# First attention of a macaron transformer block pair: three bfloat16 parts on 96 and 128 rows against two float16 parts on 32-row tiles

## The diff under test

Queries and keys are split in two float16 parts instead of three bfloat16 parts. The three products of parts (high with high, high with low, low with high) stack to 24 rows for a head, and two more rows carry the two parts of the row maximum. Each of a group's four heads has its own 32 partitions, in the tiles `Q4` and `K4` that hold all eight groups, so all groups are loaded ahead at once. The scores of the second pass are made and read two heads at a time, in two pairs of PSUM banks instead of four single banks. For a unit, the scores of all four heads come first, then the bands of all four, then the value products; one tile of the first pass is put behind the scores of each two heads and the rest behind the value products. In groups 1 to 7 the first pass goes through the heads two by two. The number of early tiles of group 0 grows from 14 to 16 pairs.

```diff
-QK_ROWS = 72
+QK_ROWS = 3 * D0
-        KT3 = z("KT3", [P, 3, GH, S], BF16)
-        QT0 = z("QT0", [P, GH, S], BF16)
+        K4 = z("K4", [P, NG, S], F16)
+        Q4 = z("Q4", [P, NG, S], F16)
-        LOOK1 += [(g, h, k) for g in range(1, NG) for lo, hi in ((0, 4), (4, N1)) for h in range(GH) for k in range(lo, hi)]
+        LOOK1 += [(g, h, k) for g in range(1, NG) for lo, hi in ((0, 4), (4, N1))
+                  for h0 in range(0, GH, 2) for k in range(lo, hi) for h in (h0, h0 + 1)]
+        PART_OF_ROW = ((0, 1, 0), (0, 0, 1))
+        SCORE_ROWS = QK_ROWS + 2
+        def head_rows(tile, g, h, rows, lo, n):
+            return tile[32 * h:32 * h + rows, g, lo:lo + n]
-        SCORE_BANKS = (2, 3, 4, 6)
-        FIRST_TILES = first2[4]
-        def score_bank(i2):
-            return bank[SCORE_BANKS[2 + i2 % 2 if i2 < FIRST_TILES else i2 % 4]]
+        FIRST_TILES = 2 * 4
+        def score_pair(i2):
+            return pair[2 if i2 < FIRST_TILES else 1 + i2 % 2]
-        RING_BANKS = (0, 1, 5)
+        RING_BANKS = (0, 1, 6)
-        M_OPS = 6
+        M_OPS = 4
...
             maxima_rows(0, 0)
-            load_group(1)
+            load_heads(1, 2, slice(0, S), qk_in[1])
+            load_heads(2, NG, slice(0, S), qk_in[2])
...
# look1
-                pe.matmul(ring_bank(use)[:, 0:nj], queries(g)[0:ROWS, h, P * ib:P * (ib + 1)], KT3[0:ROWS, g % 3, h, j0:j0 + nj],
+                pe.matmul(ring_bank(use)[:, 0:nj], head_rows(Q4, g, h, QK_ROWS, P * ib, P), head_rows(K4, g, h, QK_ROWS, j0, nj),
...
# look2(g, u, p): the waits for the exponentials, then the products
-                else:
-                    pe.wait_ge(s["s2_exp"], i2 - 3)
+                elif i2 <= FIRST_TILES + 1:
+                    pe.wait_ge(s["s2_exp"], min(i2, FIRST_TILES))
+                else:
+                    pe.wait_ge(s["s2_exp"], i2 - 1)
-                for j, h in enumerate(score_tiles(u)[k]):
-                    ins = pe.matmul(score_bank(i2)[:, ni * j:ni * (j + 1)], KT3[:, g % 3, h, P * jb:P * (jb + 1)],
-                                    queries(g)[:, h, i0:i0 + ni], start=(j == 0), stop=True, skip_group_check=True)
+                for j in range(2):
+                    h = 2 * p + j
+                    ins = pe.matmul(score_pair(i2)[:, HALF * j:HALF * j + ni], head_rows(K4, g, h, SCORE_ROWS, P * jb, P),
+                                    head_rows(Q4, g, h, SCORE_ROWS, i0, ni), start=True, stop=True, skip_group_check=True)
...
# attention on TensorE
-                        tiles = len(score_tiles(u))
-                        for k in range(tiles):
-                            look2(g, u, k)
-                            for i in ahead[k - 1:k] if k else []:
+                        for p in range(2):
+                            look2(g, u, p)
+                            for i in ahead[p:p + 1]:
                                 look1(i)
-                        look2_bands(g, u)
+                        for p in range(2):
+                            look2_bands(g, u, p)
                         values(NU * g + u - 1)
-                        for i in ahead[tiles - 1:]:
+                        for i in ahead[2:]:
                             look1(i)
...
# ScalarE: the middle part of the split is gone, as are VectorE's rest(u) and two of its six operations for the maxima
-                    for u in (2 * half, 2 * half + 1):
-                        act.wait_ge(s["p_r1"], u + 1)
-                        copy(parts[:, u, 1, :, :], rt[:, u, :, :]).then_inc(s["p_mid"], 1)
```

More of the change, by code:

```diff
@@ L37 @@
 BIG = float(2.0 ** 100)
-TWO_ONES = struct.unpack("f", struct.pack("I", 0x3F803F80))[0]
+TWO_ONES = struct.unpack("f", struct.pack("I", 0x3C003C00))[0]
 LOWEST = -3.0e38
@@ L177, in build @@
         identb = keep("identb", [P, P], BF16)
+        identh = keep("identh", [P, P], F16)
         flipb = keep("flipb", [ROWS, STRIP_ROWS], BF16)
@@ L241, in build @@
         z = Zone(zone_z)
-        MT3 = z("MT3", [3 * GH, 2, S], BF16)
+        MTR = z("MTR", [2 * GH, 2, HALF], F16)
+        z.at = zone_z + 4096
         oS = z("oS", [P, S], F32)
         zone_kt = z.at
-        KT3 = z("KT3", [P, 3, GH, S], BF16)
-        QT0 = z("QT0", [P, GH, S], BF16)
+        K4 = z("K4", [P, NG, S], F16)
+        Q4 = z("Q4", [P, NG, S], F16)
         zone_v = z.at
@@ L256, in build @@
         stripT = z("stripT", [ROWS, 2, GH, STRIP], BF16)
-        M3 = z("M3", [P, TB, GH, 3], BF16)
-        mt = [z(f"mt{i}", [P, TB, GH], F32) for i in range(3)]
+        M2 = z("M2", [P, TB, GH, 2], F16)
+        mt = [z(f"mt{i}", [P, TB, GH], F32) for i in range(2)]
         EO = z("EO", [P, 2, TB, GH], F32)
@@ L279, in build @@
         rs = z("rs", [P, 2, HALF], F32)
-        parts = z("parts", [P, 4, 3, 2, HALF], BF16)
+        parts = z("parts", [P, 4, 2, 2, HALF], F16)
         assert z.at <= 229344, z.at
-        z = Zone(ln_zone)
-        QT2 = z("QT2", [P, 2, GH, S], BF16)
-        assert z.at <= ln_zone + 16384
         wa_raw = Zone(zone_z)("wa_raw", [P, KT, 4 * D], F32)
-        z = Zone(zone_kt + 2 * GH * S)
+        z = Zone(ln_zone + 8192)
         WQK = z("WQK", [P, 2, KT, 2, D], F16)
         WV = z("WV", [P, 2, KT, D], F16)
-        assert z.at <= zone_kt + 6 * GH * S
+        assert z.at <= ln_zone + 16384
         rope = Zone(zone_v)("rope", [P, 2, S], F32)
-        qk_dram = nc.dram_tensor("qk_dram", (2, 3, D0, H0, S), BF16, kind="Internal").ap()
-        def queries(g):
-            return QT2[:, g % 3 - 1, :, :] if g % 3 else QT0[:, :, :]
+        qk_dram = nc.dram_tensor("qk_dram", (2, 3, D0, H0, S), F16, kind="Internal").ap()
+        PART_OF_ROW = ((0, 1, 0), (0, 0, 1))
+        SCORE_ROWS = QK_ROWS + 2
+        def head_rows(tile, g, h, rows, lo, n):
+            return tile[32 * h:32 * h + rows, g, lo:lo + n]
         EXP_BLOCKS, PT_BLOCKS = 18, 24
@@ L317, in build @@
                      "ln_veps ln_rstd ln_xn ln_tr ln_hi ln_lo x_new gate up silu h hhi hlo down ot yt sq sqa rs rms_v "
-                     "rms_r wa_in wa_hi wa_lo rope_in qk_mm v_mm rt1 rt2 p_hi p_r1 p_mid p_lo p_lo_d pads v9 vst m_tr m_ev s1 s1_max m_ops "
+                     "rms_r wa_in wa_hi wa_lo rope_in qk_mm v_mm rt1 rt2 p_hi p_lo_d pads v9 vst m_tr m_ev s1 s1_max m_ops "
                      "eo s2 seq_in seq_ops seq_out s2_exp pv acc_ev otr on wo_mm den quant_in q_out q_in q_sums q_signs q_abs_ q_ops q_tr q_ev w1_hi "
@@ L344, in build @@
         AT_SUMS, AT_BACK, AT_ADD, AT_STATS, AT_APPLY, AT_TURN = MT + 3, MT + 4, MT + 4, MT + 5, MT + 6, MT + 7
-        OUT_BANKS = [5, 0, 2, 3]
+        OUT_BANKS = [6, 0, 2, 3]
         QUANT_AT = {5: (0, 1), 6: (2,), 7: (3,), 8: (4,), 9: (5,)}
@@ L412, in unit_columns @@
             return i0, HALF * (half + 1) - i0
[L414 to L421, removed]
+        N2 = 2 * NU
+        LEAD, LEAD_FIRST, EARLY_PAIRS = 0, 6, 16
         PER_UNIT = [[0, 0, 0, 0, 6, 6, 6, 6, 5, 5, 4, 4]]
@@ L441, in band_of, with at_s2 @@
             return min(2 * P - at, ni), at
-        def at_s2(g, u, k):
-            return N2 * g + first2[u] + k
-        SCORE_BANKS = (2, 3, 4, 6)
-        FIRST_TILES = first2[4]
-        def score_bank(i2):
-            return bank[SCORE_BANKS[2 + i2 % 2 if i2 < FIRST_TILES else i2 % 4]]
+        def at_s2(g, u, p):
+            return N2 * g + 2 * u + p
+        FIRST_TILES = 2 * 4
+        def score_pair(i2):
+            return pair[2 if i2 < FIRST_TILES else 1 + i2 % 2]
         def pair_of(n):
@@ L668, in write_part, with load_heads @@
                 side, half = UNITS[u]
[L669 to L693, removed]
+                for a in range(3):
+                    if PART_OF_ROW[side][a] == q:
+                        dst = qk_dram[side, a, :, :, HALF * half:HALF * (half + 1)].rearrange("(b d) h t -> (d h) b t", b=2)
+                        sp.dma_start(dst, parts[:, u, q, :, :]).then_inc(qk_out[half], 16)
+            def load_heads(first, last, cols, done):
+                for h in range(GH):
+                    for side, tile in enumerate((Q4, K4)):
+                        src = qk_dram[side, :, :, GH * first + h:GH * (last - 1) + h + 1:GH, cols].rearrange("a j g t -> (a j) g t")
+                        sp.dma_start(tile[32 * h:32 * h + QK_ROWS, first:last, cols], src).then_inc(done, 16)
             def quant_load(c):
@@ L713, in maxima_rows @@
                 for h in range(GH):
-                    sp.dma_start(queries(g)[ROWS:ROWS + 3, h, HALF * half:HALF * (half + 1)], MT3[3 * h:3 * h + 3, half, 0:HALF]).then_inc(m_in[half], 16)
+                    sp.dma_start(Q4[32 * h + QK_ROWS:32 * h + SCORE_ROWS, g, HALF * half:HALF * (half + 1)], MTR[2 * h:2 * h + 2, half, :]).then_inc(m_in[half], 16)
             strips_second(0)
@@ L719, in _ @@
                 strip_first(GH + h)
-            sp.wait_ge(s["pads"], 2)
+            sp.wait_ge(s["pads"], 1)
             for half in range(2):
-                for q, done in enumerate(("p_hi", "p_mid")):
```

(128 more changed lines are left out.)

## What the kernel has to compute

```python
q = _apply_rope((x @ Wq.T).reshape(B, S, H, D), cos, sin)   # H = 32, D = 8, S = 1024
k = _apply_rope((x @ Wk.T).reshape(B, S, H, D), cos, sin)
scores = jnp.einsum('bhid,bhjd->bhij', q, k) * scale
bias = jnp.where(in_band, learnable_bias[:, jnp.clip(diag, 0, 127)], 0.0)
scores = jnp.where(causal, scores + bias, -jnp.inf)
m = jnp.maximum(jnp.max(scores, axis=-1), off)
p = jnp.exp(scores - m[..., None])
denom = jnp.sum(p, axis=-1) + jnp.exp(off - m)
out = jnp.einsum('bhij,bhjd->bhid', p, v) / denom[..., None]
out = out @ Wo.T
```

## Baseline

| | |
|---|---|
| time, median of 3 runs | 956.77 us (956.31 to 956.84) |
| the profiled execution: time, span | 957.63 us, 955.6 us |
| granted TensorE clock, mean | 0.987 |
| TensorE busy | 876.2 us (92%) |
| VectorE busy | 731.0 us (76%) |
| ScalarE busy | 601.4 us (63%) |
| GpSimd busy | 173.4 us (18%) |
| DMA, mean rate | 79 GB/s |

### Its profile

The page is one execution under the profiler, slowest core; times in us unless marked ns, Lnnn a source line. Parts: engine busy times, 40 slices in busy tenths (PEclk is TensorE's granted clock), DMA queues, the critical chain, the costliest instruction groups (busy, mean ns, idle before and its releaser), DMA issues. The chain is left out here.

```text
span 955.6 us, 19582 instructions
## 1 busy us (share of the span) xinstructions
PE 876.2 (92%) x7334; PEld 465.2 (49%) x7334; DVE 731.0 (76%) x1675; ACT 601.4 (63%) x1230; POOL 173.4 (18%) x131
## 2 busy tenths in 40 slices
PE   3999889999999999999998887899999999998797
PEld 2344433344344334345544443566666666665444
DVE  7857877788888888735457876699899899898655
ACT  5534323566666667674635645798888888887264
POOL 4010130023432451400002530000000000000154
PEclk9999979999999999999999999899999999999999
DMA  5020342542552451011210100578878777777101
GB/s 122 1 89 3 109 120 51 96 71 61 107 94 57 92 97 42 13 68 47 88 45 0 45 1 1 97 140 123 139 128 147 126 142 131 135 137 133 24 1 45
DMA packets 176918, 75.60 MB, mean 79 GB/s; under 512 B 154648, under 2 KB 172744, under 8 KB 175304
## 3 DMA queue, kind: packets, MB, share of 16 engines
q1 hardware_dynamic: 176824, 74.36, 39.2%
HBM read 30.53 MB, written 5.85 MB: 38 GB/s over the span
## 5 line engine op out<-in xcount | busy, mean ns | idle before, releaser
L1025 ACT ACTIVATE PT<-bank 128x512 f32<-128x512 f32 (+2 forms) x320 | 154.4, 559 | 101.5 <-PE bank L1436 81.6
L1927 DVE CUSTOM_DVE_ANT_0 bank<-bank,stripS 128x128 f32<-128x128 f32 (+1 forms) x224 | 130.0, 605 | 28.0 <-PE bank L1360 27.0
L1631 PE MATMUL pair<-KH,QH 128*128 128x512 f16 (+3 forms) x576 | 116.1, 329 | 10.3 <-ACT P L1106 8.8
L1674 PE MATMUL bank<-PT,VH 128*128 128x128 f16 x1728 | 118.4, 220 | 3.5 <-DMA PT<-PS 3.4
L1674 PEld LDWEIGHTS bank<-PT,VH 128*128 128x128 f16 x1728 | 104.9, 99 | 20.7 <-DMA PT<-PS 4.9
L2091 DVE SCALAR_TENSOR_TENSOR PS<-P,rec,PS 128x1024 f16<-128x1024 f32 (+7 forms) x128 | 103.6, 810 | 13.8 <-ACT PS L1126 10.2
L1360 PE MATMUL bank<-KT,QT 96*128 96x512 bf16 (+2 forms) x336 | 103.0, 331 | 10.4 <-DVE MX L1927 8.5
L782 POOL TENSOR_TENSOR rstd<-veps,mhalf 128x4 f32<-128x4 f32 x12 | 12.3, 1022 | 518.5 <-DVE veps L1781 518.5
L1126 ACT ACTIVATE PS<-P,rec 128x1024 f16<-128x1024 f32 (+7 forms) x128 | 98.0, 766 | 7.2 <-DMA PT<-PS 3.6
L2066 DVE TENSOR_REDUCE mx<-pair 128x1 f32<-128x1024 f32 (+7 forms) x128 | 96.2, 752 | 7.4 <-PE pair L1633 5.4
L1417 PE MATMUL bank<-QT,KT 128*128 128x512 bf16 (+3 forms) x384 | 96.8, 327 | 3.0 <-ACT PT L1025 2.1
(11 more groups left out here) (186 smaller groups left out, 1623.7 us busy)
## 6 DMA issues: line engine op xcount, KB each, us to landing
KT<-qk_dram SPq DMA_DIRECT2D x21, 192.0 KB
stripS<-band_rows SPq DMA_DIRECT2D x28, 128.0 KB, 2.1
qk_dram<-parts SPq DMA_DIRECT2D x12, 256.0 KB, 2.2
stripT<-seq_dram SPq DMA_DIRECT2D x27, 88.0 KB, 8.4
q_raw<-w_gu SPq DMA_DIRECT2D x4, 512.0 KB, 10.5
w_raw<-w_dense SPq DMA_DIRECT2D x2, 1024.0 KB, 6.8
w_raw<-w_q SPq DMA_DIRECT2D x2, 1024.0 KB, 4.8
PT<-PS SPq DMA_TRANSPOSE x128, 3.7
```

The source lines that it names most:

```text
L1025: act.activation(PT[:, n % 4, hs[0]:hs[-1] + 1, 0:ni], src, ACT.Exp).then_inc(s["s2_exp"], 1)
L1631: ins = pe.matmul(out, QH1[:, h % 2, l, P * ib:P * (ib + 1)], KH1[:, r, h // (H1 // GR), HALF * c:HALF * c + nj], start=(i == 0), stop=(i ...
L1674: ins = pe.matmul(to, VH1[:, l, jb, DH * grp:DH * (grp + 1)], turned_block(m, r, jb), start=(jb == 0 and i == 0), stop=(jb == nb - 1 and i ...
L1927: dve.tensor_tensor_reduce(out, out, stripS[:, h, HALF - nj:HALF], 1.0, LOWEST, ALU.add, ALU.max, mx).then_inc(s["s1_max"], 1)
```

## Timing with the edit

The kernel now needs 3.8% more time.

The kernel takes 1001.21 us (median of 4 runs, 991.63 to 1009.37) against 956.81 us before. The ratio is 1.0375, with a 95% interval of 1.0345 to 1.0404. Two of the four runs took 1008 and 1009 us and are left out of the ratio; the profiled execution is one of them (1008.26 us, span 1006.4 us, mean granted clock 0.893), and the two others took 991.6 and 994.2 us with the same kind of loss, at a clock of 0.91.

What follows compares the result with a forecast made beforehand. The prediction took TensorE to bound the first attention's steady stretch, with VectorE next. Taking 3.2 us off each of eight groups, 25.6 us in all, from 956.81 us gave 931 us, range 913 to 950.

Steps and rivals of the forecast that it cites:

- What bounds the stage: First attention's steady stretch: TensorE bounds it, busy 37.4 of 40 us (94%), with VectorE next at 34.5 (86%).
- VectorE's floor: First attention, once TensorE no longer bounds: VectorE's 29.5 us a group, less about 0.7, gives a floor near 28.8.
- Products on different row tiles overlap: First attention's score products: neighbouring heads run together in the array; pairs alone take up to 9 us off a group.
- TensorE's work falls, so the stage gets shorter: First attention: TensorE no longer bounds, so a head group loses 3.2 us, down to 31.0; eight groups give 25.6 us.
- The exchange of scores with ScalarE: First attention: the TensorE-ScalarE exchange stays, with two buffers of two heads instead of four of one; no separate price.
- What was left at zero: Shorter split of queries and keys ahead of the stage, and one large load of six groups: zero effect.
- The way to the other side: First attention: row tiles do not overlap, each of 96 units waits 0.15 us longer, 971 us; chance of slower 0.17.

## Afterwards

### Why the prediction was wrong

**What bounds the stage.** The prediction read the steady stretch of before as bound by TensorE, at 94% busy, with VectorE next, at a floor near 28.8 us a group. The runs bear out that TensorE's pace sets it: when TensorE slowed down, both engines behind it waited longer (ScalarE 78.0 us of 180 instead of 56.3, VectorE 34.4 instead of 19.5). VectorE's floor was not put to the test, as no steady group took under 33.9 us in any of the kernels.

**Products on different row tiles overlap.** The prediction counted on pairs at least. This was right: from the first of six products of 512 columns to the value products behind them it takes 0.73 us at full clock in the changed kernel, and 1.39 us with the same kernel's products stretched to 128 rows. Where four stand together, all four run at once (0.39 us from 468.53 us on). The gain was sized too large, though: up to 9 us of a group, from four products recorded with 1.03 us. That time holds the end of the last one; full products start 0.215 us apart, so the 72 of a group are 15.5 us of work, and pairs could give back 7.7 at most. The Trainium skill, "TensorE: Matmul & The Clock Gate", section "Part 3: Packing small matmuls — row/col tiling", has products on different row tiles run concurrently. The trace agrees, by this 1.39 to 0.73 us.

**TensorE's work falls, so the stage gets shorter.** This is the step that failed: 3.2 us were to come off a head group, and 6.7 came on. The sum took every duration from rows at a granted clock of 1.00 and kept that clock. In the changed kernel the clock is 0.50 for over half of each of the six steady groups (a mean of 0.68 to 0.74), and there the untouched value products too take nearly twice as long (1.94 us instead of 1.03). One group shows both sides, by the starts of ScalarE's exponentials:

| stretch of one group | before | changed | both passes on 128 rows |
|---|---|---|---|
| from the second-last unit of a group to the fourth of the next | 12.60 us | 11.40 us | 12.42 us |
| the other units, of 512 queries for the most part | 21.73 us | 29.60 us | 23.18 us |
| a group | 34.33 us | 41.0 us | 35.60 us |

The first row is at full clock in all three. There the changed kernel gains 1.2 us of 12.6 on the kernel before, and 1.0 on its own form with 128 rows. The second row is the group less the first row; it holds the fall of the clock, and loses 7.9 us, of which 1.5 are lost with 128 rows at full clock too. What the overlap would bring to a whole group at full clock was not seen: no steady group had both passes narrow, a clock of 1.00 and no added work.

**The main cause** of the slowdown is thus the granted TensorE clock, which fell because the score products of both passes use only 24 or 26 of the array's 128 rows. With all score products contracting over 128 rows, and tiles, banks, order and loads as in the changed kernel, the mean clock went from 0.91 or less back to 0.989 and the time from 1001.2 us (991.6 in its fastest run) to 965.8 us, although the overlap was lost. With equally narrow products on one shared row tile, so that TensorE was busy 59.06 of 60.02 us in a group, the clock stayed at 0.50 and the kernel took 1141.4 us; where its clock had come back for a while, it fell again around the end of 6 us with TensorE busy for 5.5, while the kernel before kept 1.00 through 3 us with 1.78 busy. So it is the narrow products, and not idle time, that hold the clock down. How many they are counts too: with only the first pass on 128 rows the mean clock was 0.985 (968.7 us), with only the second 0.951 to 0.972 (1002.9 us), and in the changed kernel's last group, which has no first pass beside it and other products on 128 rows instead, it stayed at 1.00. Why the first pass counts for more is open. The kernels with 128 rows and with one row tile also multiply other values than the changed kernel; a share of that in the clock is not excluded. The Trainium skill, "TensorE: Matmul & The Clock Gate", section "What's actually happening", names two clock levels and ties the choice to how busy TensorE has been. The two levels are those of the traces, 1.00 and 0.50; the busy time of the profile, though, does not tell which one is granted, as 98% busy at 0.50 shows.

**The exchange of scores with ScalarE.** The prediction said that it stays and gave the two buffers in place of four no price of their own. With the clock restored by 128 rows for every score product, the changed kernel still takes 965.8 us and not 956.5, a ratio of 1.0086. A group at full clock takes 35.60 us instead of 34.33, and in one such group ScalarE waits 12.7 us for TensorE instead of 10.7. This points to two buffers of two heads in place of four of one; order, buffers and the clearing of the query tile were not tried apart.

**What was left at zero.** The prediction put the shorter split of queries and keys and the one large load at nothing. Up to the first copy of the maxima the changed kernel is 7.6 us faster (136.04 against 143.59 us), which points to the shorter split; it was not tried alone. From there to the last such copy it is 57.2 us slower (320.3 against 263.1), of which 41.0 in the six steady groups (246.7 against 205.7) and 16.2 in the first (73.6 against 57.4; with 128 rows 62.5, so most of this too goes with the rows). The rest of the program differs by 1.1 us. These add to the 50.8 us between the two spans (1006.4 and 955.6 us).

**The way to the other side** that was named, 971 us, was that row tiles would not overlap and that the coarser score buffers would make each of 96 units wait 0.15 us longer. The overlap came, so it is not what happened. The kernel with 128 rows for every score product has just these two conditions, and took 965.8 us, with 0.11 us more a unit (1.27 us a group of twelve). The loss came from a term that the forecast did not name: the clock stood in the rows, 1.00 in every window, and it was kept there without a reason.

### What to carry to other kernels

When a change puts TensorE's products on fewer rows of the array, the granted clock belongs in the sum as a term of its own. Read it in the stage before and after, and price an untouched product at either level. A kernel that gains by packing narrow products needs enough full products beside them to keep the clock (the last group here had them), but mixing is not free: each change between a narrow and a full product cost 0.11 us here, and fillers ahead of the scores made the kernel slower (1020.5 us) while they raised the clock.

### What the runs showed of the hardware

- A head group with TensorE busy for 59.06 of 60.02 us (98%) ran at a granted clock of 0.50 throughout when its score products had 24 and 26 rows; with 128 rows and 32.72 of 35.61 us busy (92%) it ran at 1.00.
- In the changed kernel the clock fell after 3 us in which TensorE was busy for 1.77; the kernel before kept 1.00 through 3 us with 1.78 busy. In the changed kernel it was back at 1.00 some 24 us later, among short units with many bands and value products.
- Narrow products on different row tiles run at once, also across the two passes: four of 512 columns in 0.39 us, and six, two of which share row tiles with others, in 0.73 us up to the value products, where with 128 rows it was 1.39.
- A full product behind a narrow one, or the reverse, starts about 0.11 us later than behind its own kind (0.32 instead of 0.215 us). The step from a product on 128 columns to one on 32 costs 0.10 us too, in the changed kernel and in its form with 128 rows (0.31 us).
